# Rounded values of causal attention: bounded by two rectifiers on ScalarE in place of VectorE's clip

**Trace summary.** One profiled execution on the slowest core, in us unless ns is written; L12 is line 12 of the kernel. 1 busy time (PEld: TensorE's weight loads), 2 busy tenths in 40 slices (PEclk: granted clock), 3 DMA queues, 4 the chain that ended last, 5 costly groups with the idle time before them and its releaser, 6 DMA issues.

```text
span 459.0 us, 8722 instructions
## 1 busy us (share of the span) xinstructions
PE 383.8 (84%) x3418; PEld 324.9 (71%) x3418; DVE 332.9 (73%) x755; ACT 202.9 (44%) x351; POOL 196.3 (43%) x198
## 2 busy tenths in 40 slices
PE   1887787889869799982878589998899899999993
PEld 1666565779737687862767468897788788878882
DVE  6479898998746574479799989964477978754335
ACT  3346575647453224250421346444634555544420
POOL 2023334243415556633254477873117443931122
PEclk9999999999979899998798779999699999999997
DMA  8501020101415224000000000004000000000001
GB/s 304 205 25 64 26 65 24 43 2 41 190 43 189 97 96 116 3 0 0 2 0 0 1 0 2 2 1 160 1 1 2 0 1 1 0 2 1 0 1 46
DMA packets 6374, 20.22 MB, mean 44 GB/s; under 512 B 952, under 2 KB 1208, under 8 KB 6080
## 3 DMA queue, kind: packets, MB, share of 16 engines
q1 hardware_dynamic: 6336, 19.70, 12.4%
HBM read 19.13 MB, written 0.56 MB: 43 GB/s over the span
## 4 chain that ended last, share of the span: by engine, by line
PE 48%; DVE 29%; POOL 10%; issue 8%; ACT 3%; DMA 1%; POOLq 0%; DVEq 0%; ACTq 0%
PE ps L1364 9%; PE ps L188 6%; PE ps L189 5%; PE ps L182 4%; PE ps L184 3%; PE ps L183 3%; PE ps L988 3%; PE ps L1187 2%; POOL stg L327 2%; PE ps L1074 2%; PE ps L1228 2%; DVE prob L1486 2%; DVE den L1492 1%; DVE mx L1484 1%; POOL hid L376 1%
## 5 line engine op out<-in xcount | busy, mean ns | idle before, releaser
L1364 PEld LDWEIGHTS ps<-q1s,hid 128*128 128x128 f32 (+1 forms) x512 | 64.7, 192 | 9.1 <-issue 4.5
L1364 PE MATMUL ps<-q1s,hid 128*128 128x128 f32 (+1 forms) x512 | 67.3, 279 | 1.3 <-DVE hid L1970 1.3
L1983 DVE SCALAR_TENSOR_TENSOR hid<-ps,msc,act 128x512 f32<-128x512 f32 x56 | 41.8, 748 | 33.9 <-PE ps L1364 31.3
L820 ACT ACTIVATE act<-ps,msc 128x512 f32<-128x512 f32 x56 | 38.3, 687 | 55.7 <-PE ps L189 54.3
L188 PE MATMUL ps<-xh,w13T 128*128 128x512 f32 x112 | 50.4, 450 | 4.3 <-DVE xl L1450 1.6
L481 POOL TENSOR_TENSOR room<-room,hid 128x512 f32<-128x512 f32 x16 | 20.8, 1302 | 65.9 <-DVE hid L1970 65.6
L189 PE MATMUL ps<-xl,w13T 128*128 128x512 f32 x112 | 45.1, 402 | 0.0
L321 POOL TENSOR_TENSOR prob<-prob,rden 128x512 f32<-128x512 f32 x24 | 24.7, 1043 | 39.7 <-DVE rden L1494 39.7
L376 POOL TENSOR_TENSOR hid<-hid,room 128x512 f32<-128x512 f32 x22 | 29.2, 1328 | 28.8 <-DVE hid L1718 16.8
L1718 DVE TENSOR_TENSOR hid<-act,ps 128x512 f32<-128x512 f32 x22 | 15.1, 684 | 25.5 <-ACT act L668 25.4
L524 ACT ACTIVATE prob<-prob 128x512 f32<-128x512 f32 x26 | 16.3, 626 | 37.8 <-DVE prob L1868 22.4
(11 more groups left out here) (265 smaller groups left out, 1052.0 us busy)
## 6 DMA issues: line engine op xcount, KB each, us to landing
room<-gates_dram SPq DMA_DIRECT2D x10, 512.0 KB, 5.3
stg<-wm_dram SPq DMA_DIRECT2D x8, 448.0 KB, 4.9
wst<-w_dram SPq DMA_DIRECT2D x8, 257.0 KB, 4.2
st<-wm_dram SPq DMA_DIRECT2D x4, 448.0 KB, 4.8
st<-wl_dram SPq DMA_DIRECT2D x1, 1280.0 KB, 8.9
room<-gu_dram SPq DMA_DIRECT2D x1, 1152.0 KB, 6.6
cT<-ctx_dram SPq DMA_DIRECT2D x2, 512.0 KB, 6.3
room<-d_dram SPq DMA_DIRECT2D x1, 704.0 KB, 7.8
```

What stands on the lines that cost most here:

```text
L820: nc.scalar.activation(act[:, c, :], bank(c), ACT.Silu, scale=msc[:, g:g + 1]).then_inc(s["m_act"], 1)
L1364: ins = T.matmul(ps[:, 6 + c, P * t:P * t + P], hid[r, c, P * t:P * t + P], w2T[r, m, :], start=(m == lo and t == 0), stop=(m == hi), skip ...
L1983: V.scalar_tensor_tensor(hid[:, c, :], bank(2 + c), msc[:, g:g + 1], act[:, c, :], ALU.mult, ALU.mult).then_inc(s["m_up"], 1)
```

**Timings so far.**

| | before |
|---|---|
| time, median of 3 runs | 460.68 us (460.59 to 463.01) |
| profiled execution: its time / its span | 460.82 us / 459.0 us |
| TensorE busy | 383.8 us (84%) |
| VectorE busy | 332.9 us (73%) |
| ScalarE busy | 202.9 us (44%) |
| GpSimd busy | 196.3 us (43%) |
| chain that ended last | TensorE 48%, VectorE 29%, GpSimd 10%, issue 8%, ScalarE 3% |

**Computes.**

```python
def qgroup(w):
    w2 = w.reshape(-1, 128)
    wmax, wmin = max(w2), min(w2)              # per group
    scales = clip(wmax - wmin, 1e-5, None) / 15
    base = clip(round(-wmin / scales), 0, 15)
    return (clip(round(w2 / scales) + base, 0, 15) - base) * scales
...
k = qgroup(k); v = qgroup(v)                   # 2 heads of keys and values
scores = einsum('bhqd,bhkd->bhqk', rot(q), rot(k)) / sqrt(128)
attn = softmax(where(causal, scores, -1e30))
o = einsum('bhqk,bhkd->bhqd', attn, v)
h = hidden_states + o @ qgroup(w_o).T
```

**Patch.** For the values (not the keys) the four clips of a group leave VectorE's list. ScalarE gets a new step after the rounding of each group: four passes `relu(hi - x)` over a tile each, and after a wait for them one pass `relu(15 - y)` over the four tiles, which leaves the bounded whole number from 0 to 15. GpSimd adds `base` (the negative zero point) in place of `-MAGIC` in the same operation as before, and waits once for the group instead of once for each tile. VectorE's step that makes the bounds now signals `q_bounds`.

```diff
+        whole = sb("whole", [P, 1])
...
+            nc.gpsimd.memset(whole[:], QMAX)
...
             def values_real(c, h):
 
+                pool.wait_ge(s["v_clip"], 2 * c + h + 1)
                 for t in range(4):
-                    dequant(st, qs, kv_group(c, 1, t, h), (s["v_clip"], 4 * (2 * c + h) + t + 1), s["v_deq"])
+                    g = kv_group(c, 1, t, h)
+                    nc.gpsimd.tensor_scalar(st[:, g, :], st[:, g, :], qs["base"][:, g:g + 1], qs["scale"][:, g:g + 1],
+                                            ALU.add, ALU.mult).then_inc(s["v_deq"], 1)
...
+            def values_whole(c, h):
+
+                n = 2 * c + h
+                sc.wait_ge(s["q_bounds"], 2)
+                for t in range(4):
+                    g = kv_group(c, 1, t, h)
+                    sc.wait_ge(s["q_round"], 20 + 16 + 4 * n + t + 1)
+                    nc.scalar.activation(st[:, g, :], st[:, g, :], ACT.Relu, scale=-1.0,
+                                         bias=qs["hi"][:, g:g + 1]).then_inc(s["v_over"], 1)
+                v = st[:, 16 * c + 8:16 * c + 16, :].rearrange("p (t h) d -> p t h d", h=2)[:, :, h, :]
+                sc.wait_ge(s["v_over"], 4 * n + 4)
+                nc.scalar.activation(v, v, ACT.Relu, scale=-1.0, bias=whole[:]).then_inc(s["v_clip"], 1)
...
             kv_round(0, 1, 0)
+            values_whole(0, 0)
             unit_attT(0)
             keys_turned(1, 0)
             kv_round(0, 1, 1)
+            values_whole(0, 1)
             unit_attT(1)
             unit_exp(3)
             outputs(0)
             kv_round(1, 1, 0)
+            values_whole(1, 0)
             unit_attT(2)
...
             kv_round(1, 1, 1)
+            values_whole(1, 1)
             unit_attT(4)
             keys_turned(1, 1)
             unit_exp(5)
...
-                step(V.tensor_scalar(v["hi"], v["lo"], QMAX, None, ALU.add))
+                V.tensor_scalar(v["hi"], v["lo"], QMAX, None, ALU.add).then_inc(s["q_bounds"], 1)
+                dve.wait_ge(s["q_bounds"], bounds)
...
-            def values_clip(c, h):
-
-                for t in range(4):
-                    dve.wait_ge(s["q_round"], 20 + 16 + 4 * (2 * c + h) + t + 1)
-                    clip(kv_group(c, 1, t, h), s["v_clip"])
...
             keys_clip(1, 0)
-            values_clip(0, 0)
             keys_made(1, 0)
...
             unit_top(4)
-            values_clip(0, 1)
             unit_minus(4)
...
             unit_minus(5)
-            values_clip(1, 0)
             unit_sum(5)
...
             unit_minus(6)
-            values_clip(1, 1)
             unit_sum(6)
```

More of the change, by code:

```diff
@@ L172, in build @@
             "f_w_h", "f_w_l", "f_gu", "f_act", "f_h1", "f_hid", "f_down",
-            "x_proj", "x_act", "x_dve", "q_stats", "q_round", "q_clip", "q_deq", "w_turn", "w_act", "w_dve",
-            "w_rot", "kv_ps", "kv_raw", "k_clip", "v_clip", "v_deq", "k_diag", "k_mul", "k_turn", "k_act",
+            "x_proj", "x_act", "x_dve", "q_stats", "q_round", "q_bounds", "q_clip", "q_deq", "w_turn", "w_act", "w_dve",
+            "w_rot", "kv_ps", "kv_raw", "k_clip", "v_over", "v_clip", "v_deq", "k_diag", "k_mul", "k_turn", "k_act",
             "r_ps", "r_q1", "r_q2", "r_q",
@@ L1797, in row_scales, with row_bounds @@
                 dve.wait_ge(s["q_stats"], stats)
-            def row_bounds(lo, hi):
+            def row_bounds(lo, hi, bounds):
                 v = {n: t[:, lo:hi] for n, t in qs.items()}
@@ L1877, in _ @@
             rotate(0, 0)
-            row_bounds(0, 8)
+            row_bounds(0, 8, 1)
             keys_clip(0, 0)
@@ L1901, in _ @@
             unit_sum(1)
-            row_bounds(8, 32)
+            row_bounds(8, 32, 2)
             rotate(4, 0)
             keys_clip(1, 0)
-            values_clip(0, 0)
             keys_made(1, 0)
```

**Forecast.** TensorE was taken to bound the stage between about 280 and 306 us, with ScalarE's order counting before that. Delayed copies, partly offset by VectorE's savings, gave 460.7 + 3.6 = 464.3 us, range 460.8 to 467.0.

**Effect.** Change in run time: +0.6%.

The kernel with the change takes 465.29 us (median of 12 runs, 463.39 to 471.46), against 462.50 us for the kernel before in its 12 runs (460.26 to 465.05). The ratio is 1.006, with a 95% interval of 1.0032 to 1.0088: some 2.8 us slower (0.006 x 462.5), between 1.5 and 4.1.

What follows compares the result with a forecast made beforehand.

Steps and rivals of the forecast that it cites:

- The way to the other side: Copies have more slack than seen; TensorE keeps only the closed gaps, 0.7 + 0.6 us, and time ends at 459.4 us.
- 3.5 to 4 us more at the scores of unit 6: Scores after the last turned keys' copy start about 3.5 to 4 us later; TensorE has no idle time afterwards.
- the first wait: Copy of unit 0's transposed weights moves from 264.77 to about 267.2; TensorE's next transposes, at 265.46, move with it.
- cost and gain: ScalarE's added passes, about 2.4 us per group, delay copies; VectorE's removed clips give back at most some 1.5 us.
- a group at 2.4 us: ScalarE's four 128x128 passes at 0.39 us each, one 128x512 at 0.57, plus a semaphore wait; 9.6 us over four groups.
- at most 1.5 us: Worth of removing VectorE's sixteen clips: 0.69 us gap at second group, about 0.6 at first, nothing from last two.
- in the same way: Removing VectorE's first group of clips saves about 0.6 us, like the second group ahead of the subtraction releasing scores.
- the copy of the last turned keys above all: ScalarE's copy at 288.10, ending just before the next scores at 289.06, is the main later copy the other groups delay.

**Why the prediction was right.**

**The main cause: the place of the new passes in ScalarE's list.** The change made the kernel some 2.8 us slower (ratio 1.006) because each group of rectifiers stands ahead of a copy that TensorE needs next, and TensorE has too little idle time later to absorb the wait; for the first such copy it stood idle 1.98 us. With the same passes moved a few steps later, behind those copies, the kernel took 0.9953 of the time before (0.9913 to 0.9993). The stretch from VectorE's subtraction for unit 2, just ahead of the new passes, to TensorE's scores of unit 7 went from 39.68 to 34.57 us, where the kernel before takes 36.11. With VectorE's clips kept and the same passes added on an unrelated tile it took 1.007 of the time before: the passes at these places cost 3.0 us of the stretch by themselves. The way to the other side that the prediction named, that the copies have slack enough, did not hold.

**The size.** The prediction forecast 3.5 to 4 us more at the scores of unit 6 and 3.6 us at the end. In the trace they start 3.59 us later, and the later work of the stage keeps the shift (3.57 us at the first product with the third expert matrix). The timed runs give 2.8 us with an interval up to 4.1. That the time came out within 1 us of the forecast (465.29 against 464.3) is in part luck: the forecast started from 460.7 us, the median of three runs, where twelve gave 462.50, and its addition was 0.8 us more than measured. The prediction gave no terms between the first wait and the 3.6 us, and the pieces differ from those that it named.

**How the 3.6 us are made up.** Counted from unit 2's subtraction: 1.91 us at the transposes of unit 1, which waited for the first copy; 0.29 us more by unit 0's values, of which more below; 0.38 us taken back by unit 5's scores, where TensorE's idle gap of 0.69 us is gone but unit 1's values had waited 0.37 us for a copy behind the second group; 0.74 us lost by unit 2's values; and 1.03 us at unit 6's scores, which waited for the copy of the turned keys behind the fourth group. In the two terms of the prediction, cost and gain, the places of the passes cost 5.1 us of the stretch (39.68 against 34.57 with all groups behind the copies), and the removed clips give 1.5 back (34.57 against 36.11). With only the first group ahead of its copy the stretch took 37.31 us, so that group alone costs 2.7 us of the 5.1.

**What the prediction had of a group was a little too long.** It put a group at 2.4 us by the rate of the rounding passes (0.39 us each). Measured, four passes take 1.26 us in a row and the wide one 0.72, with 0.03 us between them, and the copy behind them starts 1.92 us after the first pass. The stall that it put at 2.4 us was 1.9.

**What VectorE's removed clips are worth.** The prediction said at most 1.5 us, from two gaps of TensorE, 0.7 us ahead of unit 5's scores and 0.6 us ahead of turning the second half's keys. With the clips left out and nothing in their place, the stretch was 0.83 us shorter (ratio 0.9964, 0.9929 to 0.9999): only the gap ahead of unit 5's scores closed. That the first group saves 0.6 us "in the same way" failed there: GpSimd, released earlier, ran beside VectorE's clips of the keys, and one clip took 1.32 us in place of 0.34, so that four took 2.08 us, nearly the 2.22 that eight took before. On this the Trainium skill, "SBUF — State Buffer", section "Who interferes with whom", says that a VectorE `tensor_scalar` in a two-port mode and a GpSimd instruction cannot both hold the ports that they share, and that whichever starts first keeps them for its whole instruction. By that rule, the trace agrees: the clip started 0.03 us after GpSimd's sum and ended 0.08 us after it. Which mode the clip ran in, the trace does not show. Where the rectifiers stood behind the copies, GpSimd was still waiting for the values at that time, the same four clips took 1.10 us, both gaps closed and the stretch was 1.54 us shorter: the bound of 1.5 us was reached there.

**What the prediction did not see.** First, the clock. Up to the turning of the second half's keys TensorE's granted clock was at its lower level, 0.50 or 1.2 GHz, in both kernels. Before, it had risen to 2.4 GHz as the keys were turned, in 1.98 us at 0.99; with the change TensorE stood idle for 1.98 us on the way there, and the rise came only during this work, which took 3.07 us at a mean of 0.59. So the change lost 1.09 us within this work, while 0.80 us ahead of it was won back, the most of it the 0.59 us gap. Second, it named the copies of transposed weights, and the copy of the last turned keys above all, as what the later groups hold up. The copy of the keys did come last for unit 6's scores, but at unit 2's values it was the copy of unit 1's outputs, two steps behind the third group, that came last.

**Whether a rectifier belongs on ScalarE at all.** The Trainium skill, "ScalarE: Activation LUTs", section "Rules for kernel authors", advises VectorE for `relu`, `max` and `min`. Here a 128x128 pass took 0.39 us on ScalarE and a two-sided clip 0.34 us on VectorE when nothing disturbed it, so a clip in two passes is dearer on ScalarE (a group 1.92 us there, four undisturbed clips 1.10 us on VectorE). It still paid, by 1.5 us of the stretch, where the passes stood in ScalarE's idle time.

**What to carry to other kernels.**

Moving work to an engine that is idle half the time is not free when the engines run fixed lists: what counts is which instruction stands right behind the new work, and who waits for it. Put the moved work behind the steps that the bottleneck waits for, and still in time for its own reader; here the same twenty passes made the kernel 0.6% slower in one order and 0.5% faster in another. Relief of a busy engine is worth no more than the idle gaps of the bottleneck that it closes: 5.3 us of clips gave 0.8 us when they were simply left out.

**What the runs showed of the hardware.**

- A VectorE `tensor_scalar` of 128x128 fp32 from SBUF to SBUF that starts during a GpSimd `tensor_tensor` of 128x512 is held until that ends: 1.32 us in place of 0.34. Each of the six traces has such a clip, begun 0.03 us after the sum, that took 1.32 to 1.33 us. An earlier start of GpSimd can so lengthen VectorE's part of the path.
- In all three kernels whose transposes waited 1.98 us for the first copy (the change, the passes on an unrelated tile, the first group alone ahead of its copy), TensorE's clock rose only after the turning of the second keys had begun, and that took 2.51 to 3.07 us at a mean granted clock of 0.59 to 0.74; in the three without that wait it took 1.91 to 1.98 us at a granted clock of 0.99 to 1.00.
- The same work after unit 7's scores took 31.38 us at a mean granted clock of 0.97 and 33.18 us at 0.88, with no difference in the program there; differences of that size between single traces say nothing about a change.
- GpSimd's `tensor_scalar` of 128x128 took 0.45 us (median) with both operands from columns of SBUF, and 0.37 us with a constant as the first.
